# Attention values by token blocks: the decayed products as stationary operand, 65 value columns moving

## The diff under test

The operands of the value matmul are exchanged. Each of the ten causal blocks (128 keys by 128 queries) of `dm` becomes the stationary operand, and the 65 columns of values move; the result stands by tokens in one bank of 128 x 260, which alternates between two banks by head. The copy to `ot`, its buffer, the transposes and their semaphores go. `attend` waits for each key block's weighing by itself, and for the copy of head h-2. An fp32 matmul is two instructions here, so `attend` goes from 8 instructions of 512 to 128 moving columns to 20 of 65.

```diff
@@ -857,7 +857,6 @@
             ga_tok = sb(s3, "ga_tok", [P, LC, NH])
             ge_tok = sb(s3, "ge_tok", [P, LC, NH])
             dm = sb(s3, "dm", [P, DM, LC, L])
-            ot = sb(s3, "ot", [HW, 2, L])
             osb = sb(s3, "osb", [P, NH, LC, HW])
             head_stats = sb(s3, "head_stats", [P, NH, LC, 6])
             head_mv = sb(s3, "head_mv", [P, NH, LC, 2])
@@ -872,7 +871,7 @@
             TOK_BANK, CT_BANK, Q_BANK, GATE_BANK, GE_BANK = 0, 2, 4, 6, 7
-            QK_BANK, OT_BANK, O_BANK, M_BANK = 0, 4, 5, 6
+            QK_BANK, O_BANK, M_BANK = 0, 4, 6
             X2_BANK, DOWN_BANK, FFN_BANK, FFN_BUFS = 0, 0, 2, 3
 
             onorm_in, xin_in, gates_in, tail_set, neg_set = (
@@ -887,8 +886,7 @@
                 sem("forget_done"), sem("ncs_done"), sem("ga_done"), sem("gm_done"), sem("ge_diff"), sem("ge_done"))
             ga_tr, ga_tok_done, ge_tr, ge_tok_done = sem("ga_tr"), sem("ga_tok_done"), sem("ge_tr"), sem("ge_tok_done")
             m_mm, diag_done, off_done, decays = sem("m_mm"), sem("diag_done"), sem("off_done"), sem("decays")
-            qk_mm, c_done, av_mm, ot_done, o_tr, o_done = (
-                sem("qk_mm"), sem("c_done"), sem("av_mm"), sem("ot_done"), sem("o_tr"), sem("o_done"))
+            qk_mm, c_done, av_mm, o_done = sem("qk_mm"), sem("c_done"), sem("av_mm"), sem("o_done")
             head_stats_done, head_mv_done, scaled_o_done = (
                 sem("head_stats_done"), sem("head_mv_done"), sem("scaled_o_done"))
             den_step, kk_half, kk_var, kk_log, kk_rs, kk_done = (
@@ -908,8 +906,8 @@
             def m_bank(h):
                 return ps[:, M_BANK + h % 2, :]
 
-            def o_bank():
-                return ps[:, O_BANK, 0:LC * HW].rearrange("p (j d) -> p j d", j=LC)
+            def o_bank(h):
+                return ps[:, O_BANK + h % 2, 0:LC * HW].rearrange("p (j d) -> p j d", j=LC)
 
             def row(h, i):
 
@@ -986,15 +984,9 @@
                                            bias=ga_tok[:, i, h:h + 1]).then_inc(off_done, 1)
                         act.activation(dm[:, h % DM, :, 0:P], dm[:, h % DM, :, 0:P], ACT.Exp).then_inc(decays, 1)
 
-                    def keep_ot(h):
+                    def keep_o(h):
                         act.wait_ge(av_mm, h + 1)
-                        if h >= 2:
-                            act.wait_ge(o_tr, h - 1)
-                        act.activation(ot[:, h % 2, :], ps[0:HW, OT_BANK, :], ACT.Copy).then_inc(ot_done, 1)
-
-                    def keep_o(h):
-                        act.wait_ge(o_tr, h + 1)
-                        act.activation(osb[:, h], o_bank(), ACT.Copy).then_inc(o_done, 1)
+                        act.activation(osb[:, h], o_bank(h), ACT.Copy).then_inc(o_done, 1)
 
                     def head_rstd(h):
 
@@ -1015,12 +1007,10 @@
                             head_decays(h + 2)
                         if h == 0:
                             act.wait_ge(ge_tr, 1)
-                            act.activation(ge_tok[:], ps[:, O_BANK, 0:LC * NH].rearrange("p (j h) -> p j h", j=LC), ACT.Copy).then_inc(ge_tok_done, 1)
-                        if 0 <= h - 1 < NH:
-                            keep_o(h - 1)
+                            act.activation(ge_tok[:], ps[:, O_BANK + 1, 0:LC * NH].rearrange("p (j h) -> p j h", j=LC), ACT.Copy).then_inc(ge_tok_done, 1)
                         if h < NH:
-                            keep_ot(h)
-                        if 0 <= h - 1 < NH:
+                            keep_o(h)
+                        if h:
                             head_rstd(h - 1)
                     rstd_of(3)
                     act.preload_act_table_set("exp_and_others")
@@ -1083,24 +1073,19 @@
 
                     def attend(h):
 
-                        pe.wait_ge(c_done, LC * (h + 1))
+
                         if h == 0:
                             pe.wait_ge(ctx_in, 16 * LC)
-                        else:
-                            pe.wait_ge(ot_done, h)
-                        for i in range(LC):
-                            last = pe.matmul(ps[0:HW, OT_BANK, i * P:L], v1[:, i, h, :], row(h, i)[0], start=i == 0, stop=i == LC - 1)
-                        last.then_inc(av_mm, 1)
-
-                    def o_transposes(h):
-                        pe.wait_ge(ot_done, h + 1)
-                        if h == 0:
+                        elif h == 1:
                             pe.wait_ge(ge_tok_done, 1)
                         else:
-                            pe.wait_ge(o_done, h)
-                        for j in range(LC):
-                            last = pe.transpose(o_bank()[:, j, :], ot[:, h % 2, j * P:(j + 1) * P], ident[0:HW, 0:HW])
-                        last.then_inc(o_tr, 1)
+                            pe.wait_ge(o_done, h - 1)
+                        for i in range(LC):
+                            pe.wait_ge(c_done, LC * h + i + 1)
+                            for j in range(i, LC):
+                                last = pe.matmul(o_bank(h)[:, j, :], row(h, i)[0][:, (j - i) * P:(j - i + 1) * P], v1[:, i, h, :],
+                                                 start=i == 0 and j == 0, stop=i == LC - 1)
+                        last.then_inc(av_mm, 1)
 
                     def gate_columns(bank, src, done):
                         for j in range(LC):
@@ -1121,13 +1106,9 @@
                         query_key(h)
                         if h == 1:
                             pe.wait_ge(ge_done, 1)
-                            gate_columns(O_BANK, ge, ge_tr)
-                        else:
-                            o_transposes(h - 2)
+                            gate_columns(O_BANK + 1, ge, ge_tr)
                         attend(h - 1)
-                    o_transposes(NH - 2)
                     attend(NH - 1)
-                    o_transposes(NH - 1)
 
                     to_channels(X2_BANK, 1, x2_tr)
```

## The program it belongs to

```python
def reference(x, ctx, ...):
    x = x + six_mamba_layers(layernorm(x))       # all but the last 100 us of the time
    # the stage of the change: q = layernorm(x), k = v = ctx, 4 heads of 64, L = 512
    log_D = where(causal, cs_i - cs_j + igate_j, -inf)
    D = exp(log_D - max_j(log_D))
    C = (q @ k.T / 8) * D                         # the decayed products, L x L
    n = max(abs(sum_j(C)), exp(-max_log_D))
    h = (C / (n + 1e-6)) @ v                      # by tokens: L x 64 for each head
    x = x + head_layernorm(h) * scale
    x = x + ffn(layernorm(x))                     # 256 -> 768 -> 256, silu gate
```

## Where the time went without the edit

| what | value |
|---|---|
| time, median of 3 runs (lowest to highest) | 863.14 us (859.57 to 864.49) |
| the profiled execution's own time, and its span | 864.8 us, 863.0 us (core 5, the slowest) |
| spans of the cores | 842.1 to 863.0 us |
| mean granted TensorE clock, cores 0 to 3 / core 5 | 0.909 to 0.911 / 0.869 |
| busy share of the span: PE, DVE, ACT, POOL | 82%, 81%, 74%, 76% |
| four `attend`, PE (L1092), 32 instructions | 13.0 us |
| four times transposes, PE (L1102), 16 instructions | 2.0 us |
| copies to `ot` (L993) and to `osb` (L997), ACT | 2.4 us, 1.5 us |

### Profiler output for the unedited kernel

How to read it: one execution, slowest core, us unless ns; L and a number is a source line. 1 busy time by engine, 2 the same in 40 slices (tenths; PEclk the granted TensorE clock), 3 DMA queues, 4 the chain that set the end, 5 groups by cost and what they waited for, 6 DMA issues and landing times. The chain is left out here.

```text
span 863.0 us, 12415 instructions; the slowest of 8 cores (842.1 to 863.0 us)
## 1 busy us (share of the span) xinstructions
PE 709.7 (82%) x3788; PEld 578.0 (67%) x3788; DVE 701.9 (81%) x1067; ACT 642.3 (74%) x1436; POOL 652.4 (76%) x313
## 2 busy tenths in 40 slices
PE   1748899899889788897897878987988886868778
PEld 0637788688778676786786767866877674734345
DVE  4148799898899899899989999989989889845742
ACT  3269878878879889798898897987988978522320
POOL 2059998798798999989999999999999899520000
PEclk9977778778799899898999998989979987685879
DMA  7040210400400402103002020030030200010000
GB/s 169 8 112 1 63 49 1 111 1 1 111 0 2 110 1 65 47 1 112 1 2 111 1 83 29 1 99 0 3 98 1 99 2 1 1 31 0 1 0 25
DMA packets 19861, 33.51 MB, mean 39 GB/s; under 512 B 7890, under 2 KB 13330, under 8 KB 19796
## 3 DMA queue, kind: packets, MB, share of 16 engines
q1 hardware_dynamic: 17922, 32.67, 13.5%
q10 hardware_dynamic: 1874, 0.05, 0.2%
HBM read 31.99 MB, written 0.72 MB: 38 GB/s over the span
## 5 line engine op out<-in xcount | busy, mean ns | idle before, releaser
L719 POOL TENSOR_TENSOR hb<-dx,b_all 128x1024 f32<-128x1024 f32 x192 | 448.0, 2362 | 1.6
L485 ACT ACTIVATE da<-delta,neg_a 128x256 f32<-128x256 f32 (+1 forms) x768 | 334.3, 475 | 28.9 <-DVE hb L780 19.5
L620 PE MATMUL ht<-ident,hb 128*128 128x128 f32 x1536 | 246.1, 302 | 40.1 <-DVE acc L792 16.3
L620 PEld LDWEIGHTS ht<-ident,hb 128*128 128x128 f32 x1536 | 202.2, 156 | 72.3 <-DVE hb L780 28.0
L775 DVE TENSOR_TENSOR_SCAN hb<-da,hb 128x512 f32<-128x512 f32 x192 | 228.9, 1212 | 24.2 <-ACT da L485 17.4
L734 POOL TENSOR_TENSOR acc_p<-acc_p,scaled 128x1024 f32<-128x1024 f32 x72 | 170.1, 2362 | 26.3 <-ACT scaled L515 26.1
L779 DVE TENSOR_TENSOR_SCAN hb<-da,state,hb 128x256 f32<-128x256 f32 x192 | 141.2, 735 | 12.8 <-issue 6.4
L780 DVE TENSOR_TENSOR_SCAN hb<-da,state,hb 128x256 f32<-128x256 f32 x192 | 138.9, 724 | 0.0
L571 PE MATMUL fr<-sq,w_in 128*128 128x256 f32 x384 | 100.6, 404 | 3.6 <-DVE xc L758 2.3
L515 ACT ACTIVATE scaled<-ht,c_tok 128x512 f32<-128x512 f32 x144 | 98.3, 683 | 5.9 <-PE ht L620 5.8
L583 PE MATMUL fr<-xs,conv_diag 128*128 128x256 f32 x384 | 95.5, 394 | 0.0
(11 more groups left out here) (165 smaller groups left out, 784.8 us busy)
## 6 DMA issues: line engine op xcount, KB each, us to landing
b_all<-b_dram SPq DMA_DIRECT2D x48, 512.0 KB, 7.8
w_in<-in_L_attn_W_in SPq DMA_DIRECT2D x1, 1024.0 KB
w_int<-in_L_ffn_w_gate SPq DMA_DIRECT2D x3, 256.0 KB, 9.8
w_int<-in_L_ffn_w_up SPq DMA_DIRECT2D x3, 256.0 KB, 10.5
w_int<-in_L_ffn_w_down SPq DMA_DIRECT2D x3, 256.0 KB, 8.6
x_nat<-in_x SPq DMA_DIRECT2D x1, 512.0 KB, 6.5
w_out<-in_L_attn_W_out SPq DMA_DIRECT2D x1, 512.0 KB
v<-in_ctx SPq DMA_DIRECT2D x4, 128.0 KB, 5.2
```

The costliest lines, as they stand in the source:

```text
L485: last = act.activation(da[:, at % DA, t0, t:], delta[:, s % 2, c, t:], ACT.Exp, scale=neg_a[:, c, n:n + 1])
L620: last = pe.transpose(ht[:, (JB * m + j) % HT, c * P:(c + 1) * P], hb[:, m % HB, c, j * P:(j + 1) * P], ident[:])
L719: pool.tensor_tensor(hb[:, m % HB], dx[:], b_all[:, s % 2, m % N, :].unsqueeze(1).broadcast_to([P, EC, T]), ALU.mult).then_inc(dbx_done, 1)
```

## Measured

The edit cost 1.1% of the run time.

| | before | after |
|---|---|---|
| time, median of 6 runs (lowest to highest), us | 862.43 (858.67 to 866.45) | 870.3 (868.24 to 872.25) |
| ratio after / before, 95% interval | | 1.0108 (1.0059 to 1.0158) |
| profiled execution: own time, slowest core's span | 864.8, 863.0 | 872.25, 870.5 |
| attention, by core (start of `ga` to the first copy to `x2t`), us | 46.1 to 46.9, one core 44.2 | 53.7 to 54.4 |
| mean granted clock in that stretch, by core | 0.68 to 0.71, that one core 0.75 | 0.50 to 0.52 |

What follows compares the result with a forecast made beforehand. The prediction took TensorE to bound the attention up to the last weighing, then VectorE until the feed-forward part. Gains of 0.56 and 0.3 us, with head 0's value matmuls unchanged, gave 0.9 us and 862.3 us, range 858 to 867 us.

Steps and rivals of the forecast that it cites:

- The sum: Over the attention and VectorE's tail: 0.56 + 0.3 = 0.9 us gained, 0.1% of the time, giving 862.3 us.
- the strongest rival: Short matmuls behind weight loads keep TensorE at 0.50; products of heads 2 and 3 take 4.7 us each; about 867 us; chance 0.13.
- pitch rule: Value matmuls: 224 ns per short instruction at the low clock, 103 ns at the high; twenty take 4.5 us at the low clock.
- The second gain: Start of VectorE's tail: without head 1's transposes and copy, its first norm starts when the last weighing ends; about 0.3 us.
- The gain from head 0's transposes: TensorE's path in the attention: head 0's transposes stand on it and go with the change; 0.56 us.
- the hoped gain: Whole kernel: 0.56 us from head 0's transposes and 0.3 us at VectorE's tail, together 0.9 us.

## Review

### Why the prediction was wrong

**The main cause.** With 65 columns moving behind each load of 128, TensorE's clock stayed at 0.50 from the first head's value matmuls to the end of the attention, where before the change it rose to 1.00 behind the first head's value matmuls and, after a fall, again within the second head's. With 128 columns moving behind the same loads, and nothing else different but the padding and the wider output that this needs, the attention took 45.5 to 46.5 us instead of 53.7 to 54.4 us, and the kernel as long as before the change (ratio 0.9998, 0.9964 to 1.0032, against 1.0108, 1.0059 to 1.0158, with 65 columns).

**The step that failed.** I predicted 862.3 us, within 858 to 867 us; it took 870.3 us. The sum priced head 0's value matmuls in their new form at an equal 4.5 us and let everything after them run as before. It took the clock's rise at that place as given: the later products, the second head's value matmuls and what follows them stood in the sum with nothing for the clock. The low clock was only the strongest rival, with a chance of 0.13 for a time more than 0.5% longer. But the rise came behind those very matmuls, the ones that the change rewrites. Equal duration was taken for equal work: the same 4.46 us now consist of 20 loads with short moves between them.

**The rival's size.** The prediction did name this mechanism, short matmuls behind weight loads that keep the clock at 0.50, but priced it at 4.7 us, for the products of heads 2 and 3 alone, which gave 867 us. From the chains of the slowest cores the loss is: products of heads 2 and 3, 2 x (4.56 - 2.35) = 4.4 us; the matmul that spreads the maxima of head 2, 2.00 - 1.15 = 0.85 us; head 1's value matmuls, 4.46 - 3.67 = 0.8 us; less the transposes of head 0, 0.56 us. That makes 5.5 us up to the end of the last products. Another 1.9 us arises after it, in VectorE's norms and additions, under which the value matmuls of heads 2 and 3 lay before. At the low clock these take 8.74 us. ScalarE's fixed order has the copy of a head's output ahead of the last factor of the head before it. So this factor, whose inputs were ready, comes only when the value matmuls of the next head have ended, and VectorE waits for it twice, 1.65 and 0.81 us:

```profile
820.44 0.17 DVE L1253 TENSOR_TENSOR kk<-kk,den 128x4 f32<-128x4 f32 x1 [1.65 <-ACT kk L996]
...
823.86 0.39 ACT L989 ACTIVATE osb<-ps 128x260 f32<-128x260 f32 x1 [3.45 <-PE ps L1086]
...
824.71 0.16 DVE L1253 TENSOR_TENSOR kk<-kk,den 128x4 f32<-128x4 f32 x1 [0.81 <-ACT kk L996]
```

VectorE's tail starts 0.6 us sooner behind the last products than before (0.25 against 0.85 us), which leaves 1.9 us. The prediction had no term for this. Whether another order on ScalarE saves these waits wasn't tried.

Together 7.4 us, which is what the attention grew by between the two slowest cores; the medians of the whole kernel differ by 7.9 us.

**What held.** The duration of the new form at the low clock, estimated at 4.5 us from the pitch of the short matmuls before (224 ns), was 4.46 us. At the high clock the same pitch rule (103 ns) gives 2.1 us, and with 128 columns moving a head took 2.10 us. Both lie close, though the second is the form with 128 columns; with 128 columns in the first head alone, the second head's 20 matmuls of 65 columns took 2.38 us on the two cores whose clock stayed at 1.00. The second gain, that VectorE starts the first norm of its tail (L1231) right behind the last weighing (L1224), shows on the slowest core of the kernel with 128 columns moving:

```profile
795.36 0.28 DVE dm L1224
795.64 0.07 DVE den L1231
```

The norm starts 30.7 us after `ga` there, against 31.0 us before. The gain from head 0's transposes (0.56 us) was nearly used up on that core by slower value matmuls of heads 0 and 1 (4.57 and 4.06 us against 4.46 and 3.67 us). So of the hoped gain, 0.9 us, the attention shows 0.4 us on that core, and 0.7 us by the medians over the cores that take the same course of the clock (46.1 against 46.8 us). It can't be seen in the ratio.

**Number of matmuls, and width of a load.** The Trainium skill, page "TensorE: Matmul & The Clock Gate", section "Part 1: The HAM clock gate", says that TensorE's default state is throttled, that sustained matmul activity releases it, and that this is a matter of time and not of the number of matmuls. The trace agrees that the number doesn't matter (20 instructions instead of 8 in the old order: 46.1 to 46.8 us, as before). It doesn't agree if activity is read as the profile's busy time: TensorE was shown busy without a gap from 795.06 to 823.84 us and stayed at 0.50. The same page, section "LDWEIGHTS (loading the stationary operand)", has the load's time grow with the number of stationary columns; the trace agrees in kind, with 40 matmuls of 32 moving columns in the old order, each behind a load of 65 columns, in 4.34 us (109 ns each), against 20 of 65 moving columns behind loads of 128 in 4.46 us (223 ns each), both at 0.50.

**What stays open.** With 128 columns in head 0 alone, the clock rose, fell again on six cores and didn't come back (attention 51.2 to 51.3 us), and held on two (43.6 and 43.7 us). It held on one core of the kernel before as well (44.2 us). What decides between the two, and whether a form exists that keeps the clock up on every core, wasn't tried. Short moves aren't the whole account of the low clock either: the products and the matmuls that spread the maxima move 512 to 128 columns, and 6.56 us of them without a gap ran at 0.50 in the changed kernel with no rise. Their stationary operands have 64 and 4 rows, those of the value matmuls, behind which it rose elsewhere in the attention, 128; the number of rows was never varied. Nor do the runs separate short moves from few columns moved in the same time.

### What to carry to other kernels

Before a matmul is turned round so that the small side moves, look at what the clock does behind it: if a rise follows these matmuls, everything after them is at stake, and not only their own duration. A matmul that is bound by its weight load has columns to spare: moving 128 instead of 65 cost 0.11 us in the first head, at the low clock, and gave back some 8 us of the attention. And where a stage can run at either clock, price its followers at both, also those that an engine behind them hides.

### What was not expected of the hardware

- A trace can show TensorE busy in every microsecond for 28.8 us and the clock at 1.2 GHz throughout. The share of the weight loads doesn't tell it by itself: it was 4.28 of 4.40 us with 65 columns moving, with no rise, and 4.38 of 4.60 us with 128, with a rise behind it. Only the granted clock shows it.
- Before the change the clock did not rise once and stay: on seven of eight cores it rose behind the first head's value matmuls, fell to 0.57 and 0.61 (means of the next 0.60 and 3.70 us) behind the products, and was at 1.00 again for the next products.
- In the old order of the operands, moving half of the columns in pieces of 32 made the attention 10 us longer (57.1 us on most cores against 46.1 to 46.9 us). In the new order, moving 128 columns instead of 65 made it 8 us shorter (46.1 against 54.1 us, medians over the cores).
- With 128 columns in the first head alone, the matmuls of 65 columns behind it ran on at 1.00 on two cores of eight (2.38 us for head 1 instead of 4.46 us), and the attention took 43.6 and 43.7 us, the shortest seen. A clock that is up can hold through moves that didn't raise it.
